# Hyperbolic attention inside a two-layer decoder: another order of its preparation, stores on two queues, another form order in step 0

## The diff under test

TensorE projects splits 4 and 5 before it transposes batch 3, where it did so after it; ScalarE follows that order. SyncE stores the first half of the norms before it waits for the first two splits and loads them. Splits 2 to 4 are stored by SyncE, 5 to 7 by ScalarE's queue. In step 0, pairs 0 and 1 take the product form and pairs 2 and 3 the form of two roots; in all later steps pairs 0 and 2 take the product form, as in all steps before.

```diff
--- before.py
+++ after.py
@@ -2028,6 +2028,7 @@
             parts_stored = s.sem("parts_stored")
             norms_stored = s.sem("norms_stored")
             NORM_STORES = 11
+            SP_SPLITS = 5
             qk_loaded = [s.sem(f"qk_loaded{n}") for n in range(2)]
             o_clean = s.sem("o_clean")
             dist = s.sem("dist")
@@ -2063,10 +2064,15 @@
 
                 return (2 * n + 2) % 3
 
+            def form_of(it, p):
+
+                return (p // 2, p % 2) if it == 0 else (p % 2, p // 2)
+
             def place(n):
 
                 it, p = n // UNITS, (n % UNITS) // 2
-                return it, p % 2, 2 * (p // 2) + n % 2
+                form, half = form_of(it, p)
+                return it, form, 2 * half + n % 2
 
             def due(n, at):
 
@@ -2074,14 +2080,17 @@
                 return it if (n - at) % UNITS == 0 and 0 <= it < STEPS else None
 
             with s.block() as block:
+                def put_split(eng, n, done):
+                    dram = (qx, kx)[n % 2]
+                    b = n // 2
+                    for a in range(3):
+                        eng.dma_start(dram[G * b:G * b + G, a, :, :, :].rearrange("g d i t -> g (d i) t"), parts[:, n, a, :]).then_inc(done, 16)
+
                 @block.sync
                 def _(sp):
                     def store_split(n, done):
-                        dram = (qx, kx)[n % 2]
-                        b = n // 2
                         sp.wait_ge(lo_ready, n + 1)
-                        for a in range(3):
-                            sp.dma_start(dram[G * b:G * b + G, a, :, :, :].rearrange("g d i t -> g (d i) t"), parts[:, n, a, :]).then_inc(done, 16)
+                        put_split(sp, n, done)
 
                     def store_norms(part):
                         steps = (slice(0, G), slice(G, STEPS))[part]
@@ -2129,14 +2138,14 @@
                         sp.dma_start(k[SPLIT:SPLIT + 3, par, :, :], onesd.rearrange("a (i t) -> a i t", i=1).to_broadcast([3, HPG, SEQ])).then_inc(ones_in, 16)
                     for n in range(2):
                         store_split(n, first_stored)
+                    store_norms(0)
                     sp.wait_ge(first_stored, 96)
                     load_splits(0)
-                    store_norms(0)
                     sp.wait_ge(norms_stored, 16 * NORM_STORES)
                     load_norms(0)
                     load_splits(1)
                     load_norms(1)
-                    for n in range(2, SPLITS):
+                    for n in range(2, SP_SPLITS):
                         store_split(n, parts_stored)
                     store_norms(1)
                     sp.wait_ge(parts_stored, 48 * (SPLITS - 2))
@@ -2201,13 +2210,17 @@
                         project_qk(3)
                         project_v(1)
                         head_norms(3)
+                        project_qk(4)
+                        project_qk(5)
                         turn_x(3)
-                        for b in range(2, BATCH):
-                            project_qk(2 * b)
-                            project_qk(2 * b + 1)
-                            project_v(b)
-                            head_norms(2 * b)
-                            head_norms(2 * b + 1)
+                        project_v(2)
+                        head_norms(4)
+                        head_norms(5)
+                        project_qk(6)
+                        project_qk(7)
+                        project_v(3)
+                        head_norms(6)
+                        head_norms(7)
                         pe.wait_ge(ones_in, 64)
                         pe.wait_ge(x_copied, BATCH)
                         pe.wait_ge(rest_ready, SPLITS)
@@ -2240,7 +2253,8 @@
                         mm.then_inc(side, 1)
 
                     def values(it, c):
-                        pe.wait_ge(w_ready, 2 * it + c % 2 + 1)
+                        form, half = form_of(it, c)
+                        pe.wait_ge(w_ready, 2 * it + form + 1)
                         if c == 0:
                             if it == 0:
                                 pe.wait_ge(o_clean, 1)
@@ -2248,7 +2262,7 @@
                                 pe.wait_ge(o_copied, it)
                         for i in range(HPG):
                             mm = pe.matmul(psO[32 * i:32 * i + VW, :], va[:, CH * (it // G) + c, HPG * (it % G) + i, :],
-                                           t[:, (2 * it + c % 2) % T_QUADS, 2 * (c // 2) + i // 2, SEQ * (i % 2):SEQ * (i % 2) + SEQ],
+                                           t[:, (2 * it + form) % T_QUADS, 2 * half + i // 2, SEQ * (i % 2):SEQ * (i % 2) + SEQ],
                                            start=(c == 0), stop=(c == CH - 1))
                         mm.then_inc(used, 1)
 
@@ -2402,11 +2416,11 @@
                         inverse_high(0)
                         middle(2)
                         inverse_middle(0)
+                        square_and_high(4)
                         middle(3)
-                        square_and_high(4)
-                        copy_x(3)
                         square_and_high(5)
                         middle(4)
+                        copy_x(3)
                         middle(5)
                         square_and_high(6)
                         square_and_high(7)
@@ -2414,6 +2428,9 @@
                         middle(7)
                         norms(1)
                         norm_middle(1)
+                        for n in range(SP_SPLITS, SPLITS):
+                            act.wait_ge(lo_ready, n + 1)
+                            put_split(act, n, parts_stored)
                         inverse_high(1)
                         inverse_middle(1)
 
@@ -2499,7 +2516,7 @@
                         dve.wait_ge(side, n + 1)
                         dve.wait_ge(dpos_ready, n + 1)
                         if it >= 3:
-                            dve.wait_ge(used, CH * (it - 3) + 2 * (k // 2) + form + 1)
+                            dve.wait_ge(used, CH * (it - 3) + max(p for p in range(PAIRS) if form_of(it - 3, p) == (form, k // 2)) + 1)
                         dve.scalar_tensor_tensor(out=unit(t, n), in0=psR[:, side_slot(n), :, :].rearrange("p i t -> p (i t)"), scalar=CAP, in1=dpos[:, n % 2, :],
                                                  op0=ALU.min, op1=ALU.mult).then_inc(t_ready, 1)
```

## What the kernel has to compute

```python
def _L1_attn_ref(x, Wq, Wk, Wv, Wo):
    ...
    q = split_heads(x @ Wq.T)
    k = split_heads(x @ Wk.T)
    v = split_heads(x @ Wv.T)
    q_norm_sq = jnp.sum(q * q, axis=-1, keepdims=True)
    k_norm_sq = jnp.sum(k * k, axis=-1)[:, :, None, :]
    qk = jnp.einsum('bhnd,bhmd->bhnm', q, k)
    diff_sq = jnp.maximum(q_norm_sq + k_norm_sq - 2.0 * qk, 0.0)
    denom = jnp.maximum((1.0 - CURV * q_norm_sq) * (1.0 - CURV * k_norm_sq), 1e-06)
    cosh_arg = jnp.maximum(1.0 + 2.0 * CURV * diff_sq / denom, 1.0)
    distance = jnp.where(cosh_arg > 1.0, jnp.arccosh(jnp.maximum(cosh_arg, 1.0 + 1e-12)), 0.0)
    attn = jax.nn.softmax(-distance, axis=-1)
    out = jnp.einsum('bhnm,bhmd->bhnd', attn, v)
    ...
    return out @ Wo.T
```

## Where the time went without the edit

| | |
|---|---|
| time, median of 3 runs | 1381.49 us (1377.48 to 1388.93) |
| the profiled execution: time, span | 1367.83 us, 1365.8 us |
| TensorE matmul busy | 974.9 us (71%) |
| VectorE busy | 962.9 us (71%) |
| ScalarE busy | 762.0 us (56%) |
| GpSimd busy | 492.1 us (36%) |
| hyperbolic stage, in the timeline | 667.4 to about 1211.8 us |

### Profiler output for the unedited kernel

How to read it: one execution, slowest core, us unless ns; L and a number is a source line. 1 busy time by engine, 2 the same in 40 slices (tenths; PEclk the granted TensorE clock), 3 DMA queues, 4 the chain that set the end, 5 groups by cost and what they waited for, 6 DMA issues and landing times. The chain is left out here.

```text
span 1365.8 us, 17519 instructions
## 1 busy us (share of the span) xinstructions
PE 974.9 (71%) x5593; PEld 495.0 (36%) x5593; DVE 962.9 (71%) x2073; ACT 762.0 (56%) x986; POOL 492.1 (36%) x294
## 2 busy tenths in 40 slices
PE   5887822589999637999364678887787889164385
PEld 2553221256666436998120001111111112034384
DVE  6676598368888263555678999999999999236511
ACT  4204513226666603443243599999999999931031
POOL 0000000200000005664145686888678786200075
PEclk9997965659999957999575555555555555655588
DMA  4001000213110006663234100100010000020064
GB/s 145 0 0 28 0 0 19 68 38 98 42 35 25 9 32 201 214 210 128 75 93 135 44 23 27 41 25 23 24 36 34 24 23 0 0 64 5 36 185 138
DMA packets 59289, 80.25 MB, mean 59 GB/s; under 512 B 13185, under 2 KB 36540, under 8 KB 58944
## 3 DMA queue, kind: packets, MB, share of 16 engines
q1 hardware_dynamic: 50208, 67.33, 15.5%
q0 software_dynamic: 3968, 8.13, 2.0%
q10 hardware_dynamic: 5024, 3.67, 0.8%
HBM read 63.56 MB, written 15.34 MB: 58 GB/s over the span
## 5 line engine op out<-in xcount | busy, mean ns | idle before, releaser
L2483 POOL TENSOR_TENSOR hb_t<-hb_t,hb_r 128x1024 f32<-128x1024 f32 x124 | 330.0, 2699 | 110.1 <-ACT hb_r L2301 110.1
L2238 PE MATMUL hb_psR<-ha_q,ha_k 20*128 20x512 bf16 x256 | 126.3, 592 | 59.8 <-DVE hb_dpos L2495 59.4
L2495 DVE TENSOR_SCALAR hb_dpos<-hb_psR 128x1024 f32<-128x1024 f32 x128 | 155.6, 1217 | 18.9 <-PE hb_psR L2229 10.1
L2503 DVE SCALAR_TENSOR_TENSOR hb_t<-hb_psR,hb_dpos 128x1024 f32<-128x1024 f32 x128 | 155.1, 1212 | 0.0
L2250 PE MATMUL hb_psO<-hb_t,ha_va 128*9 128x512 f32 x512 | 111.5, 969 | 56.2 <-ACT hb_t L2324 56.2
L1843 ACT ACTIVATE ga_att<-ga_psB 128x512 f32<-128x512 f32 (+3 forms) x256 | 102.1, 453 | 74.5 <-PE ga_psB L1775 69.8
L1864 DVE TENSOR_REDUCE ga_nm<-ga_psA 128x1 f32<-128x128 f32 (+3 forms) x256 | 114.3, 485 | 36.0 <-PE ga_psA L1751 32.5
L2229 PE MATMUL hb_psR<-ha_q,ha_k 78*128 78x512 bf16 x256 | 126.2, 595 | 10.0 <-DVE hb_t L2503 3.0
L2512 DVE SCALAR_TENSOR_TENSOR hb_r<-hb_t 128x1024 f32<-128x1024 f32 x64 | 124.5, 1946 | 0.0
L2324 ACT ACTIVATE hb_t<-hb_t 128x4096 f32<-128x4096 f32 x32 | 113.8, 3602 | 0.0
L1625 POOL MEMSET ga_q<- 64x8192 bf16 x1 | 6.9, 6920 | 248.5 <-POOLq L1552 248.5
(11 more groups left out here) (469 smaller groups left out, 2213.5 us busy)
## 6 DMA issues: line engine op xcount, KB each, us to landing
m2x_e_w<-in_L_ffn_W_dram SPq DMA_DIRECT2D x78, 256.0 KB
m1x_e_w<-in_L_ffn_W_dram SPq DMA_DIRECT2D x23, 256.0 KB, 3.2
ga_q<-qx SPq DMA_DIRECT2D x48, 96.0 KB
ha_q<-hqx SPq DMA_DIRECT2D x48, 96.0 KB
ha_k<-hkx SPq DMA_DIRECT2D x16, 288.0 KB
hy_fwd<-in_const_fwd_dram SPq DMA_DIRECT2D x1, 2048.0 KB
f_down<-in_L_ffn_W_dram ACTq DMA_DIRECT2D x4, 512.0 KB, 4.7
hsx<-hp_aparts SPq DMA_DIRECT2D x6, 288.0 KB, 4.3
```

The source lines that it names most:

```text
L2238: mm = pe.matmul(psR[:, side_slot(n), i, :], k[SIDE:SIDE + SROWS, it % 2, i0 + i, P * c:P * c + P], q[SIDE:SIDE + SROWS, it % 2, i0 + i, : ...
L2483: pool.tensor_tensor(tt, tt, r[:, (2 * it + form) % R_QUADS, k, :], ALU.add).then_inc(sum_ready, 1)
L2495: dve.tensor_scalar(dpos[:, n % 2, :], psR[:, dist_slot(n), :, :].rearrange("p i t -> p (i t)"), 0.0, None, ALU.max).then_inc(dpos_ready, 1)
L2503: dve.scalar_tensor_tensor(out=unit(t, n), in0=psR[:, side_slot(n), :, :].rearrange("p i t -> p (i t)"), scalar=CAP, in1=dpos[:, n % 2, :] ...
```

## On the chip

The kernel needs nearly the same time, 0.34% less.

On record the changed kernel took 1376.97 us (median of 20 runs, 1373.10 to 1385.74) against 1381.66 us for the kernel before (20 runs): a ratio of 0.9966, 95% interval 0.9951 to 0.9982, so about 4.7 us faster. The forecast was 9 us.

What follows compares the result with a forecast made beforehand. The prediction took the path into the first distance matmul, then VectorE pacing the loop, as the bound. Terms of 4, 4 and 1 us summed to 9 us, from 1381.5 to 1372 us, range 1363 to 1382.

Steps and rivals of the forecast that it cites:

- Term one: Start of the first distance matmul: norm stores issued first bring the norm loads, and so the matmul, forward; 4 us.
- The preparation 4 us earlier: TensorE before the first distance matmul: projecting splits 4 and 5 earlier brings the last remainder's end forward by about 4 us.
- Term two: VectorE's unit 9: three splits on ScalarE's queue free about 13 us of SyncE, ending the 4.04 us wait; 4 us.
- two queues slowing each other: Part stores: ScalarE's issue also delays second inverses, so norm loads and unit 16 wait; 10 us lost, 4 gained, 1387 us.
- Term three: Form order in step 0: roots and GpSimd sums start earlier, partly out of the way of VectorE's products; 1 us.
- That what brings VectorE's units forward reaches the end: The loop: VectorE paces it, with ScalarE's product roots idle 31.2 us in 16 steps, so earlier units should shorten the end.

## Afterwards

### Why the prediction was too large

The direction was right on record (0.9966) and the size was not: 9 us forecast, 4.7 us on record, and 0.4 and 2.5 us by two further sets of times (0.0003 x 1383.26 us and 0.0018 x 1385.20 us). The forecast had three terms: the first distance matmul 4 us earlier, a wait of 4 us for stored parts at VectorE's unit 9 gone, and 1 us from the form order. The first two failed, with 0.1 and 1.4 us in place of 4 and 4. The outcome has one main cause: both waits that the change wanted to end are set by transfers that use few DMA engines. Part stores moved at 93 to 95 GB/s with a DMA share of 0.26 to 0.27, which is 4.2 to 4.3 of 16 engines, and part loads at a share of 0.20, which is 3.2; neither the order of issue nor the number of queues altered that. With the parts laid out so that stores spread over 16 engines and loads over 8, and nothing else altered, the changed kernel went to 1373.67 us, 0.9920 of the kernel before (0.9888 to 0.9951), and the hyperbolic stage from 544.6 to 533.2 us. There the first two terms came out about as priced: VectorE's first clip was 4.2 us earlier than in the kernel before (37.0 against 41.2 us from the stage's start), and its unit 9 was 8.5 us earlier (66.2 against 74.7). The kernel before with the same two layouts had 0.9965 (0.9943 to 0.9987), so the parts of the change that do nothing with slow transfers are worth some 6 us on top of fast ones (0.9920 against 0.9965 of 1384 us; the two intervals just overlap).

**Term one, the first distance matmul 4 us earlier: wrong, it moved by 0.1 us (40.4 against 40.5 us from the stage's start).** The prediction read the wait for the norm rows as the end of a chain of stores, and took the norm loads to land as soon after their issue as before. They were issued 6 us earlier, and landed no earlier, because the part loads, 576 KB at 78 GB/s, had themselves been pushed from 24.4 to 28.0 us and the norm loads now queued right behind them: the matmul waited 7.04 us for the norm rows in place of 2.72. The norm stores moved ahead alone left VectorE's first clip at 41.2 us and the time at 1.0000 of the kernel before; with the loads laid out for 8 engines, and nothing else altered in the changed kernel, the clip fell from 41.5 to 36.9.

**The preparation 4 us earlier: right, and worth nothing by itself.** Its last remainder ended 33.4 us from the stage's start against 37.8. TensorE's order alone left the first clip at 41.6 us (ratio 1.0014, 0.9996 to 1.0032). Only with both layouts does it count: the first clip is at 37.0 with the new order and at 39.2 with the old.

**Term two, the wait of 4.04 us at unit 9 gone: wrong, it fell to 2.64 us, and the unit started 1.5 us earlier.** This is the step that failed most plainly. The prediction divided SyncE's issue time by the number of queues: three of six splits moved, 13 us of its time freed. But 4 us for a split was the time in which its data drained (384 KB at 96 GB/s take 4.1 us), not a cost of issuing. With two queues a split took 8 to 10 us on SyncE. Two queues alone gave a ratio of 1.0021 (1.0007 to 1.0036) and unit 9 at 74.5 us against 74.7. The prediction had named this case, two queues slowing each other, and priced it with a cost that did not appear: the second inverses were not held up so far that norm loads or unit 16 waited.

**Term three, the forms, 1 us: not seen alone, and larger with fast transfers.** With the form order alone product roots did start 6.1 us earlier, with a ratio of 0.9995 (0.9971 to 1.0019). With both layouts half of GpSimd's sums run before VectorE's next product: two kernels that are level at unit 9 differ by 4.2 us at unit 16, and their four products of step 1 take 10.1 us with the old forms and 6.1 us with the new. The difference is still 4.3 us at ScalarE's last long pass.

**That what brings VectorE's units forward reaches the end: wrong for the change's own lead of 1.5 us.** The changed kernel was 1.5 us ahead at unit 9, but its loop ended behind: ScalarE's last long pass (128x4096) started 1.3, 0.8 and 3.0 us later than in the kernel before, in its three traces. A product of VectorE takes 1.2 us alone and up to 3.4 us beside a sum of GpSimd, so the loop gives and takes in steps of up to 2.2 us, as some products meet a sum and others don't: on record the changed kernel was 1.2 us ahead at unit 24 and 1.1 us behind at unit 32. With GpSimd adding 64 of 1024 columns in both kernels, 126 of 128 products took 1.2 us, and the lead of 1.5 us on ScalarE was the same from the fifth to the last of its long passes. A lead of 6 us at unit 9, which the kernel before gets from the layouts alone, was 1.2 us at the last long pass of its one trace, though its times are 4.8 us shorter (0.9965); whether the same collisions took it was not tested. The changed kernel with both layouts and TensorE's old order is level with it at unit 9 and was 5.5 us ahead of the kernel before at that pass. The other kernels with both layouts and the new forms, with leads of 8 to 10 us at unit 9, kept theirs (stage 533.2 to 535.9).

What stays open is the size of the change itself. Its stage is 1.0 and 1.2 us shorter in two traces and 0.5 us longer in a third, which fits the later sets of times (0.9997 and 0.9982) better than the 4.7 us on record; no single part of it reaches 0.997. Even the shorter stages owe nothing to the loop: what follows its last long pass took 16.4 us in the trace of before and 14.0 to 14.4 us in these three, with the eight matmuls of the output projection at 2.08 us against 1.16 to 1.98, as TensorE's clock was granted. So no trace shows where a gain would come from, and that the forecast had the direction right on record may be luck. Whether the time on record was a favourable set, or the parts together are worth 2 or 3 us that one trace each can't show, the runs don't settle.

### What to carry to other kernels

When a DMA queue looks busy, read the DMA share and the rate of that stretch first: here a flat rate at a share near 4/16 or 3/16 was the sign that each transfer used only that many engines. Then try a layout in which the outermost dimension on both sides is larger: 128 for the stores and 8 for the loads freed both waits here, where a second queue and another order of issue had moved neither. Before counting an earlier start of a small load as a gain, ask what larger load is now right ahead of it. And before reading a gain of 1 us from a stage's length, look at the granted clock of its last matmuls.

### What the runs showed of the hardware that was not expected

- The issue time of a DMA is not a fixed cost, and grew with what was still in transfer: the same three stores of a split took 1.8 us at the start of the preparation, 4 us in a row of six on one queue, 8 to 10 us on two queues, and 1.4 us when spread over 16 engines.
- A second queue brought no more engines: the rate was 96 GB/s with one queue (kernel before, 725 to 735 us of the span) and 93 to 95 GB/s with two.
- A VectorE pass that reads two operands from SBUF (the product, 128x1024 f32) took 1.21 us with GpSimd idle and up to 3.43 us beside a GpSimd addition of the same size, while VectorE's passes that read from PSUM stayed at 1.21 to 1.23 us beside the same additions. With GpSimd adding 64 of 1024 columns the products took 1.2 us in the mean.
- The tail of the stage changed by 2.3 us with TensorE's granted clock alone: the same eight matmuls took 2.08 us at half the full clock and 1.16 us at the full clock.
